# Conv and token attention with a KAN layer: full-width products for variance and key sums, first taps on ScalarE, an earlier group norm, one more v on VectorE

**Profile.** The page is one execution under the profiler, slowest core; times in us unless marked ns, Lnnn a source line. Parts: engine busy times, 40 slices in busy tenths (PEclk is TensorE's granted clock), DMA queues, the critical chain, the costliest instruction groups (busy, mean ns, idle before and its releaser), DMA issues.

```text
span 384.9 us, 3479 instructions
## 1 busy us (share of the span) xinstructions
PE 365.1 (95%) x1072; PEld 181.0 (47%) x1072; DVE 340.4 (88%) x482; ACT 303.8 (79%) x383; POOL 16.9 (4%) x24
## 2 busy tenths in 40 slices
PE   3789989899999999999999999999999999999996
PEld 2324436555555554464554555444444444443442
DVE  3698999999997999988899958998997989998991
ACT  2326755569748999998999989999997999997930
POOL 9100000100001002000000000000000000000000
PEclk9989999899999999999999999999999999999999
DMA  8900000000000000000000000000000000000000
GB/s 297 398 1 0 3 0 0 0 3 0 0 2 0 1 1 2 0 0 0 2 0 1 1 29 0 0 0 2 0 0 0 29 0 2 0 0 27 0 2 28
DMA packets 3348, 7.97 MB, mean 21 GB/s; under 512 B 384, under 2 KB 2944, under 8 KB 3072
## 3 DMA queue, kind: packets, MB, share of 16 engines
q1 hardware_dynamic: 2752, 7.08, 4.7%
q10 hardware_dynamic: 576, 0.66, 0.6%
HBM read 6.69 MB, written 1.05 MB: 20 GB/s over the span
## 4 chain that ended last, share of the span: by engine, by line
PE 63%; ACT 0%; DVE 0%; issue 0%; DVEq 0%
PE ps L1131 32%; PE ps L1111 25%; PE ps L390 1%; PE ps L1059 1%; PE ps L1071 1%; PE ps L359 1%; PE ps L374 1%; ACT arena L585 0%; PE ps L1048 0%; PE ps L1052 0%; PE ps L1044 0%; DVE x L1587 0%; PE ps L1014 0%; PE ps L1002 0%; DVE dev L386 0%
## 5 line engine op out<-in xcount | busy, mean ns | idle before, releaser
L1111 PE MATMUL ps<-arena,w 128*128 128x512 f32 x288 | 129.0, 595 | 0.5 <-DVE arena L1666 0.5
L1131 PE MATMUL ps<-arena,w 128*128 128x512 f32 x288 | 126.2, 593 | 0.8 <-DVE x L1587 0.8
L1657 DVE TENSOR_TENSOR arena<-arena 128x2048 f32<-128x2048 f32 (+1 forms) x42 | 91.0, 2186 | 7.7 <-ACT arena L602 7.7
L1131 PEld LDWEIGHTS ps<-arena,w 128*128 128x128 f32 x288 | 54.4, 190 | 67.2 <-issue 63.8
L602 ACT ACTIVATE arena<-arena,kn 128x2048 f32<-128x2048 f32 (+1 forms) x42 | 79.8, 1913 | 4.3 <-DVE arena L1666 3.0
L1111 PEld LDWEIGHTS ps<-arena,w 128*128 128x128 f32 x288 | 53.4, 190 | 60.5 <-issue 59.0
L1666 DVE SCALAR_TENSOR_TENSOR arena<-arena 128x1024 f32<-128x1024 f32 x40 | 48.1, 1222 | 2.0 <-PE ps L1111 1.4
L1412 DVE SCALAR_TENSOR_TENSOR arena<-arena,vecs 128x528 f32<-128x528 f32 x64 | 46.7, 792 | 0.0
L1679 DVE SCALAR_TENSOR_TENSOR arena<-arena,vecs 128x512 f32<-128x512 f32 x64 | 45.4, 746 | 0.1
L578 ACT ACTIVATE arena<-arena,neg_knots 128x512 f32<-128x512 f32 x64 | 42.5, 709 | 0.0
L585 ACT ACTIVATE arena<-arena,kn 128x2048 f32<-128x2048 f32 (+1 forms) x21 | 40.3, 1919 | 1.4
(11 more groups left out here) (157 smaller groups left out, 331.1 us busy)
## 6 DMA issues: line engine op xcount, KB each, us to landing
w<-in_w SPq DMA_DIRECT2D x2, 2304.0 KB, 13.2
x<-in_x SPq DMA_DIRECT2D x4, 256.0 KB, 4.9
out<-x SPq DMA_DIRECT2D x4, 256.0 KB, 2.1
arena<-in_wa ACTq DMA_DIRECT2D x1, 288.0 KB, 4.1
arena<-in_wb SPq DMA_DIRECT2D x2, 128.0 KB, 5.5
consts<-in_consts ACTq DMA_DIRECT2D x1, 192.0 KB, 3.1
arena<-in_consts ACTq DMA_DIRECT2D x1, 136.0 KB, 5.7
vecs<-in_vecs ACTq DMA_DIRECT2D x1, 28.0 KB, 4.4
```

The costliest lines, as they stand in the source:

```text
L1111: ins = nc.tensor.matmul(ps[:, HIDDEN_BANKS[m % 2], :], w1[:, k, m * P:(m + 1) * P], operand(n, k), start=(i == 0), stop=(i == SLOTS - 1))
L1131: ins = nc.tensor.matmul(ps[:, OUT, :], w2[:, m, k, :], operand(n, k), start=(m == 0 and i == 0), stop=(m == MT - 1 and i == SLOTS - 1))
L1657: nc.vector.tensor_tensor(powers[:, j, part(h)], powers[:, j, part(h)], clamps[:, j, part(h)], ALU.mult)\
```

**Starting point.**

| | before |
|---|---|
| median of 3 runs | 386.67 us |
| profiled execution, its own time | 387.1 us |
| its span | 384.9 us |
| TensorE (PE) busy | 365.1 us (95%) |
| VectorE (DVE) busy | 340.4 us (88%) |
| ScalarE (ACT) busy | 303.8 us (79%) |
| first product of a projection begins | 13.96 us |
| group norm's first normalised image begins (DVE) | 13.08 us |
| copy of a centred chunk out of PSUM (DVE), eight in all | 686 ns each |
| near clamp of a tile (ACT), in tiles 1 to 19 | 2000 ns each |
| PE idle in the last stretch, 330 to 384 us | 3.14 us |

**Task.**

```python
x = x + conv_attention(group_norm(x))        # x: (8, 128, 16, 16)
#   1x1 conv to q, k, v; depthwise 3x3 conv of each; heads of 16 channels
#   q, k over their norms; scores; keep the top ranks; softmax; times v
t = tokens(x)                                # (8, 256, 128)
n = layernorm(t)
q, k, v = n @ Wq + bq, n @ Wk + bk, n @ Wv + bv
att = softmax(q @ k.T)
col = att.sum(axis=1)
y = (col / (1e-9 + col))[..., None] * v @ Wo + bo
t = t + relu(batchnorm(y)) + n
def kan_layer(x, w_base, w_spline):
    return silu(x) @ w_base.T + einsum("nig,oig->no", b_splines(x), w_spline)
n = layernorm(t)
t = t + kan_layer(kan_layer(n, w1...), w2...)  # 128 -> 512 -> 128, 8 splines
```

**Modification.** The variance and the key sums are computed by products whose result already stands on all 128 channels (a full matrix, or a column broadcast to one, as the stationary side). The inverse root and the reciprocal are then taken on ScalarE as the exponential of a multiple of the logarithm, on 128x512, and the separate spreading products are gone. VectorE no longer copies the centred values: it multiplies them out of PSUM. The first of the nine taps of q and k is done by ScalarE. The v of chunk 2, nine products before, becomes nine steps of VectorE as the v of chunk 3 already was. Group norm is done in two halves of the images, and the small constants go to GpSimd. In tiles 11, 13, 15, 17 and 19 the near clamp is VectorE's. Tables of ScalarE are loaded by hand. The orders of steps on PE, DVE and ACT are new.

```diff
-V_LATE = True
+LATE = (2, 3)                      # chunks whose v is taken on VectorE
-NEAR = tuple(range(20))
+NEAR = (0, 1, 2, 3, 4, 5, 6, 7, 8, 9, 10, 12, 14, 16, 18)

         def ln_var(eng, j, c):
-            for m in range(CH // P):
-                ins = nc.tensor.matmul(ps[:, ATTENTION[c][2], m:m + 1], sq[c % 2][:, m * P:(m + 1) * P], mean_w[:, 0:1],
-                                       start=True, stop=True)
+            nc.tensor.matmul(ps[:, ATTENTION[c][2], :], mean_w[:, :], sq[c % 2], start=True, stop=True)\
...
-        def ln_keep(eng, j, c):
-            nc.vector.tensor_copy(xc[c % 2], ps[:, ATTENTION[c][1], :]).then_inc(s_ln[j]["centred"], 1)
-        def ln_sd(eng, j, c):
-            nc.scalar.activation(devs(c), ps[:, ATTENTION[c][2], 0:CH // P], ACT.Sqrt, bias=eps[:, 0:1])\
-        def ln_inv(eng, j, c):
-            nc.vector.reciprocal(devs(c), devs(c)).then_inc(s_ln[j]["inv"], 1)
-        def ln_bcast(eng, j, c):
-            for m in range(CH // P):
-                ins = on_channels(ps[:, ATTENTION[c][2], m * P:(m + 1) * P], dev[...])
+        def ln_log(eng, j, c):
+            nc.scalar.activation(xc[c % 2], ps[:, ATTENTION[c][2], :], ACT.Ln, bias=eps[:, 0:1]).then_inc(s_ln[j]["log"], 1)
+        def ln_inv(eng, j, c):
+            nc.scalar.activation(xc[c % 2], xc[c % 2], ACT.Exp, scale=-0.5).then_inc(s_ln[j]["inv"], 1)
         def ln_scale(eng, j, c):
-            nc.vector.tensor_tensor(chunk(xn, c), xc[c % 2], ps[:, ATTENTION[c][2], :], ALU.mult)\
+            nc.vector.tensor_tensor(chunk(xn, c), xc[c % 2], ps[:, ATTENTION[c][1], :], ALU.mult)\
...
             def key_sums(c):
                 for b in range(BC):
-                    for h in range(2):
-                        for m in range(2):
-                            ... matmul(ps[:, ATTENTION[c][1], 2 * b + h:2 * b + h + 1], e1[u][:, j, h * P:(h + 1) * P],
-                                       einv[:, u, j:j + 1], start=(m == 0), stop=(m == 1))
+                    for m in range(2):
+                        ... matmul(ps[:, ATTENTION[c][1], b * N:(b + 1) * N], einv[:, u, j:j + 1].to_broadcast([P, P]),
+                                   e1[u][:, j, :], start=(m == 0), stop=(m == 1))
-            def key_scales(c):
-                for j in range(2 * BC):
-                    ins = on_channels(ps[:, ATTENTION[c][2], j * P:(j + 1) * P], col[:, 2, c % 2, j:j + 1])
...
+            def key_log(c):
+                nc.scalar.activation(q1[c % 2], ps[:, ATTENTION[c][1], :], ACT.Ln, bias=col_eps[:, 0:1]).then_inc(s_clog, 1)
+            def key_inverse(c):
+                nc.scalar.activation(q1[c % 2], q1[c % 2], ACT.Exp, scale=-1.0).then_inc(s_rec, 1)
             def key_factor(c):
-                (three small steps on 128x4)
+                nc.vector.tensor_scalar(q1[c % 2], q1[c % 2], -COL_EPS, 1.0, ALU.mult, ALU.add).then_inc(s_scl, 1)
...
+            def first_taps(c):
+                for t in conv_parts(c):
+                    nc.scalar.activation(acc[c % 2][:, t, 0:CHUNK_ROWS - 1, :], tap(t, 0, c), ACT.Copy,
+                                         scale=vecs[:, V_WDW + 9 * t:V_WDW + 9 * t + 1]).then_inc(s_tap0, 1)
...
+                def near_clamp(n, h=None):
+                        nc.vector.tensor_scalar(clamps[:, 1, part(h)], dist[:, part(h)], kn[:, 0:1], 0.0, ALU.subtract, ALU.min)\
+                            .then_inc(s_near, weight(h))
```

More of the change, by code:

```diff
@@ L40 @@
 RING = 3
+TANH_SET, SQRT_SET, LOG_SET, SILU_SET = 0, 3, 6, 18
 ORDER = tuple(range(1, SLOTS)) + (0,)
@@ L180, in build @@
         at(spline_end)
-        v = [take(CHUNK_ROWS * IMG) for c in range(NC - 1 if V_LATE else NC)]
-        v.append(v[0])
+        v = [take(CHUNK_ROWS * IMG) for c in range(NC - len(LATE))]
+        v.extend(v[c - 2 if len(LATE) > 1 else 0] for c in LATE)
         wqk = take(2 * P)
@@ L204, in build @@
         v1 = [take(CH) for u in range(2)]
-        if V_LATE:
-            images_v.append(take(1, (CHUNK_ROWS + 3) * ROW))
+        if LATE:
+            images_v.append(take(1, (len(LATE) * CHUNK_ROWS + 3) * ROW))
         assert used[0] <= ARENA
@@ L279, in slots, with conv_parts, taps_before, k_convolved @@
             return ring[:, n % RING, k:k + count, :].rearrange("p k n -> p (k n)")
+        def conv_parts(c):
+            return (0,) if c in K_PRODUCTS else (0, 1)
+        def taps_before(c):
+            return 8 * sum(len(conv_parts(i)) for i in range(c))
+        def k_convolved(eng, c):
+            count = len([i for i in K_PRODUCTS if i < c])
+            if count:
+                eng.wait_ge(s_kc, count)
         def freed(eng, n, part):
@@ L656, in spline_steps @@
-                distances(1, 0, 4)
+                squares(0, 0, 1)
+                norms(3, 0, 1)
+                qkt_out(2, 1)
+                key_log(1)
+                key_inverse(1)
+                load_set(SILU_SET)
+                silu(0)
+                relu_out(1)
+                norms(3, 1, 2)
+                square(1, 1)
+                norms(3, 2, 4)
+                load_set(LOG_SET)
+                log_variance(1, 1)
+                inverse(1, 1)
+                head_exp(2)
@@ L657, in spline_steps @@
+                h_copy(0, 0)
+                distances(1, 0, 2)
+                norm_inverse(3)
+                distances(1, 2, 4)
                 centre_distances(1)
                 near_clamp(1)
+                squares(1, 1)
+                h_copy(0, 1)
+                qkt_out(3, 0)
+                distances(2, 0, 1)
                 spread_out(2)
-                distances(2, 0, 1)
+                distances(2, 1, 2)
+                squares(1, 0)
+                distances(2, 2, 4)
@@ L842, in _ @@
-            gate_sum(0)
-            projected(1, 2)
-            projected(1, 0)
-            touched(ACT.Sqrt)
-            spline_root()
-            projected(1, 1)
-            norms(0, 0, 3)
-            projected(1, 3)
+            spline_root()
+            projected(1, 2)
+            projected(1, 1)
+            projected(1, 3)
+            projected(1, 0)
+            load_set(TANH_SET)
+            gate_sum(0)
+            first_taps(1)
+            norms(0, 0, 4)
+            load_set(LOG_SET)
@@ L850, in _ @@
+            norm_inverse(0)
             projected(2, 2)
-            norms(0, 3, 4)
-            norm_sd(0)
-            projected(2, 3)
+            load_set(TANH_SET)
+            gate_sum(1)
             v_out(0)
-            touched(ACT.Exp)
-            gate_sum(1)
+            projected(2, 0)
+            projected(2, 1)
             qkt_out(0, 0)
-            projected(2, 1)
+            projected(3, 2)
             qkt_out(0, 1)
             gate_sum(2)
-            projected(3, 2)
-            projected(2, 0)
@@ L863, in _ @@
-            projected(3, 1)
-            gate_sum(3)
-            head_exp(0)
-            norms(1, 0, 4)
-            touched(ACT.Sqrt)
-            norm_sd(1)
-            spread_out(0)
-            projected(3, 3)
+            first_taps(2)
+            norms(1, 0, 3)
+            projected(2, 3)
+            gate_sum(3)
+            load_set(LOG_SET)
+            head_exp(0)
+            projected(3, 0)
+            norms(1, 3, 4)
+            projected(3, 3)
+            norm_inverse(1)
+            spread_out(0)
@@ L871, in _ @@
+            projected(3, 1)
             square(0, 0)
-            projected(3, 0)
-            deviation(0, 0)
             qkt_out(1, 0)
             qkt_out(1, 1)
+            log_variance(0, 0)
+            inverse(0, 0)
             query_out(0)
             key_out(0)
-            touched(ACT.Exp)
             exps(0, 0)
             exps(0, 1)
+            first_taps(3)
+            key_log(0)
+            key_inverse(0)
             v_out(1)
-            value_out(0)
-            norms(2, 0, 1)
+            head_exp(1)
@@ L884, in _ @@
+            norms(2, 0, 2)
             relu_out(0)
-            norms(2, 1, 3)
-            head_exp(1)
-            norms(2, 3, 4)
+            norms(2, 2, 4)
             square(1, 0)
-            touched(ACT.Sqrt)
-            deviation(1, 0)
+            norm_inverse(2)
             spread_out(1)
-            norm_sd(2)
+            log_variance(1, 0)
+            inverse(1, 0)
+            act.wait_ge(s_prep, 1)
             with act.If(act.value_load(uneven[0:1, 0:1], min_val=0, max_val=1) == 0):
@@ L912, in _, with group_means, value_fold @@
             pe.wait_ge(s_consts_in, 16)
-            for j in range(2):
-                pe.wait_ge(s_gin, j + 1)
-                nc.tensor.matmul(ps[:, GN, j * B:(j + 1) * B], group_mean, gstat[:, j, :], start=True, stop=True)\
-                    .then_inc(s_gps, 1)
-            pe.wait_ge(s_wb_in, 32)
-            nc.tensor.matmul(ps[:, Z, 0:P], wvin[:, 0:P], wvin[:, P:2 * P], start=True, stop=True)
-            nc.tensor.matmul(ps[:, Z, P:P + 1], wvin[:, P:2 * P], vecs[:, V_BV:V_BV + 1], start=True, stop=True)\
```

(197 more changed lines are left out.)

941 lines of the change are left out of this document (414 added, 527 removed).

**Effect.** The kernel now needs 1.6% less time.

The kernel after takes 380.12 us, the median of 4 runs (379.35 to 381.25), beside 386.19 us for the kernel before in the same runs. The ratio is 0.9842, with a 95% interval of 0.9803 to 0.9881: faster by 1.6%, some 6 us, where 16.7 us were forecast. The profiled execution took 379.46 us (387.1 before); its span is 377.6 us (384.9 before). These two lie 7.6 us apart, the medians 6.1.

A forecast was written before the change was run, and what follows sets the result against it. VectorE was taken to bind until about 100 us, TensorE after. An earlier spline start (6 us) and spreads gone behind it (9.3 us) made about 15 us, plus 2 to 3 from packing: 370 us, range 362 to 378.

The forecast's parts named there:

- its two terms: An earlier start of the spline products, 6 us, and layer-norm and key spreads gone from TensorE behind it, 9.3 us.
- better packing: VectorE's queue packing better under the new order, worth 2 to 3 us more.
- the products behind some 100 us lie wholly on the path: Behind the spline start TensorE loses five layer-norm spreads (5.4 us) and three key spreads (3.9 us), all 9.3 us counting.
- the start of the spline products comes 6 us earlier: Before about 100 us VectorE reaches tile 0 sooner: 9 us given up, 2.5 from group norm, 6 us of taps added.
- 9.1 us off TensorE: Nine v products of chunk 2 leaving TensorE, a third of 27.3 us, part of 23.0 us it loses in all.
- in the head the amount of VectorE's work sets the pace: Until about 100 us VectorE binds, busy 19.49 of 20 us, so how soon it reaches tile 0 counts.
- 2.5 were booked: Earlier group norm near the kernel's begin, claimed to give about 2.5 us towards the earlier spline start.
- VectorE might become the limit behind 100 us: Strongest counter-case: nine extra taps and late clamps leave TensorE waiting behind 100 us; 390 us, slower given 0.03.
- the products of new shape cost as much as the old: The variance and key-sum products on TensorE change shape at about equal cost.

**Why the prediction was wrong in size.**

The forecast was 370 us (362 to 378), 16.7 us faster; the measured time is 380.12 us, 6 us faster. The direction was right, and of its two terms one came out near its size.

The main cause of what was gained: TensorE has no slack from the first ten records of spline products to the end, and what it is rid of there comes off the time. From the begin of that stream to the end of the span the kernel took 284.5 us before and takes 275.1 us after, 9.4 less. When 28 products of 128x128 that nobody reads (32 spreads had been there) were put back in that part alone, it took 281.1 us, and the kernel 385.86 us beside 387.54 for the kernel before: with a ratio of 0.9973 (0.9944 to 1.0001) no gain can be told any more.

The main cause of what was missed: the stream of spline products begins 2.1 us later, where the forecast had it 6 us earlier and 2 to 3 us more from better packing. Of the 8.1 us between 6 earlier and 2.1 later, 3.2 are TensorE's clock: with nine products that nobody reads in TensorE's holes the clock stayed up and the stream began at 99.31 us instead of 102.54. The other 4.9 are not the clock, as 99.31 is still only 1.1 us earlier than before (100.45). Of them 2.6 are missing already at the end of layer norm 2 of chunk 0, which with the clock up is 3.4 us earlier than before and not 6, and 2.3 are lost between there and the stream.

Point by point:

- That the products behind some 100 us lie wholly on the path, and are worth 9.3 us: the path is right, and the size, 9.4 us measured, is right in part by luck. The forecast took the spreads alone at their busy time, 9.3 us. In a full stretch four spreads occupy 0.89 us, so the eight groups of four that went are 7.1 us, and the wider variance product costs 0.4 of them. Chunk 1's key sums, 1.7 us, which the forecast had not counted, left this part as well, as they now stand ahead of it. About 1 us of the 9.4 is not accounted for.
- That the start of the spline products comes 6 us earlier, and 2 to 3 us more by better packing: this is the step that failed. The start came 2.1 us later (100.45 to 102.54 us). The lead is there at first: layer norm 2 of chunk 0 is done at 80.6 us instead of 83.3 (VectorE's last step of it begins at 79.90 and takes 0.69 us; 82.63 and 0.68 before), 2.7 earlier. But from there to the stream it takes 21.9 us instead of 17.1, 4.8 more. Some 2.5 of these are TensorE's clock: with nine products that nobody reads in TensorE's holes the same stretch takes 19.4 us (79.9 to 99.3 us), and the layer norm itself is done 0.7 us sooner.
- What makes up the other 2.3 us of that stretch was not shown. It is not the key sums of chunk 1 (1.7 us) that TensorE now does there: behind them it still waits 0.61 us for VectorE's last step of tile 0. One thing that the forecast did not count is where tile 0's second half now stands. Before, VectorE finished the second half of tile 0 and took the row maxima of chunk 1 after it; now it takes the maxima, two taps and the reciprocal first, and ScalarE likewise has its last square of that half (98.49 us) behind chunk 1's softmax. So the start of the stream hangs on the query, key and scores of chunk 1, the very products that the clock slowed. VectorE in order of time, first before the change:

```profile
99.17 1.23 DVE L1666 SCALAR_TENSOR_TENSOR arena<-arena 128x1024 f32<-128x1024 f32 x1
...
100.97 1.28 DVE L1555 TENSOR_REDUCE nmax<-ps 128x2 f32<-128x512 f32 x2
```

and after it:

```profile
96.85 0.69 DVE L1617 TENSOR_REDUCE nmax<-ps 128x2 f32<-128x512 f32 x1 [1.34 <-PE ps L1150]
...
98.81 0.17 DVE L1623 RECIPROCAL einv<-esum 128x4 f32<-128x4 f32 x1
98.90 2.33 DVE L1722 TENSOR_TENSOR arena<-arena 128x1024 f32<-128x1024 f32 x2
101.26 1.22 DVE L1731 SCALAR_TENSOR_TENSOR arena<-arena 128x1024 f32<-128x1024 f32 x1
```

  No run put the second half of tile 0 back ahead of the maxima, so what this order costs stays open.
- The clock was left out of the forecast altogether. The nine v products of chunk 2 had filled TensorE's waits between 74 and 90 us. Without them it idles 4.2, 1.8 and 3.8 us in three holes, and the granted clock is 0.64 and then 0.51 from 88 to 96 us, 1.2 GHz in place of 2.4 for most of that time, just where query, key, scores and value of chunk 1 are the chain. With nine products that nobody reads in those holes the clock was at 1.0 from 60 us on and the kernel took 376.87 us. With the nine v products themselves put back there it took 377.19 us. So giving the v of chunk 2 to VectorE, which the forecast booked as 9.1 us off TensorE, cost some 3 us.
- That in the head the amount of VectorE's work sets the pace: wrong as the only limit of the part behind 75 us, where it mattered. With the nine products that nobody reads in, and with VectorE's last seven taps of q and k of chunk 3 done on one row of 33 (7.5 us of work left out), the kernel took 376.82 us, against 376.87 with the whole taps. ScalarE, which the forecast did not weigh in this part, is busy without a pause from 80.6 to 96 us there, and VectorE waits for it. With whole taps both are full: VectorE 19.84 of the 20 us from 80 to 100, ScalarE 15.83 of the 16 from 80 to 96. Until 74 us the chain of waits does run through VectorE nearly all the time, and there the 2.7 us of lead were made. Group norm's first normalised image begins 1.8 us earlier (11.25 us against 13.08), where 2.5 were booked; what ScalarE's first taps gave was not measured.
- That VectorE might become the limit behind 100 us by the extra taps and clamps: it did not. TensorE waits there for the last half of tile 0, 0.6 us, and for one sum at an output's end, 0.8 us. With the five clamps back on ScalarE and the nine products that nobody reads in, the kernel took 377.01 us, no different.
- That the products of new shape cost as much as the old: near enough. The eight variance products are busy 9.4 us against 7.8, in part at the lower clock (8.4 with those nine products in), the key sums 7.7 against 7.5.

Part of the distance also lies in the clock of single runs. The executions of the kernel after with a mean granted clock of 0.986 took 379.35 and 379.46 us, those with 0.982 and 0.978 took 380.79 and 381.25.

**What to carry to other kernels.**

Split the kernel at the point from which one engine never pauses: behind it, what that engine is rid of comes off the time one for one, and ahead of it, the same saving may be worth nothing. Look then at which steps of the other engines that point waits for, and at what a new order puts ahead of them. Before products are taken out of a stretch in which TensorE already waits, look at which chain runs through it: the holes may lower the clock for the products that are left on that chain, and then even products of no use pay. An engine's share over the whole span says nothing of the 16 us in which it is full and others wait for it.

**What the runs showed of the hardware.**

- TensorE's granted clock fell to half in several places. In the kernel after it was 0.64 from 76 to 80 us, after a hole of 4.17 us that ended at 74.53; it was 1.0 again from 80 to 88, while the engine was busy 3.0 of 8 us, and 0.64 and 0.51 from 88 to 96, around and after the end of a hole of 3.81 us at 88.24. A long hole is not needed: in the kernel before it was 0.57 from 72 to 76 us, where no hole from 60 us on had been longer than 0.83 us, though many of the products there were narrow (one column, or 128):

```profile
72.00:76.00 4.00, 3.30 (x11) 2.52 (x11) 3.87 (x8) 0.93 (x3) 1.26 (x1) 0.57 0.00 0
```

  Nor do the same products always get the same clock: up to 70 us TensorE has the same order with and without the nine products that nobody reads, and from 52 to 56 us the clock was 1.00 in one trace and 0.63 in the other. What decides it was not shown.
- A product of 128x512 took 1.02 us at 2.4 GHz (two records) and 1.91 at 1.2 GHz. With these nine in, 7.7 us of work, the four executions lay within 0.85 us of each other; without them and with less work on VectorE they fell into two groups 3 us apart.
- A logarithm and an exponential in a row needed no table load between them: the logarithm took 0.70 us, and the exponential followed at once. The Trainium skill, page ScalarE: Activation LUTs, section Table sets: the hidden batching unit, says that one set holds both. The kernel after has 14 table loads of 1283 ns; the one before had 18.
- A whole-array product with its result on all channels takes hardly more of TensorE than the narrow ones that it replaced: 0.86 us in the full stream for one 128x512 variance product, against 0.79 us for four of one column each.
